# A two-layer adaLN block on one core: the loops of all stages but the attention written out at build time

## The edit

Every loop of an engine outside the attention becomes a loop of the program that builds the kernel: its body is emitted once for each turn, with the turn's number as a constant. `wait_alone`, which for a register value waits first for 1 and then for the register, waits once for the constant. The attention's own loop stays.

```diff
 def wait_alone(eng, sem, value):
+    if isinstance(value, int):
+        eng.wait_ge(sem, value)
+        return
     r = eng.to_reg(value)
     eng.wait_ge(sem, 1)
     eng.wait_ge(sem, r)
...
-                with dve.Fori(0, NG - 1) as g:
+                for g in range(0, NG - 1):
                     o.turn(g, LN_STEPS, LN_STEPS)
...
-            with eng.Fori(0, (TILES - HEAD) // 2) as i:
+            for i in range(0, (TILES - HEAD) // 2):
                 for u in range(2):
                     w = (HEAD + u) % 2
                     step(i * 2 + (HEAD + u), w, i + (HEAD + u) // 2)
...
-            with eng.Fori(1, NG - 1) as g:
+            for g in range(1, NG - 1):
                 for u in range(G):
                     step(g, u)
                     ahead(g, u)
```

More of the change, by code:

```diff
@@ L230, in _ @@
                 sp.nop().then_inc(q_out, 16)
-                with sp.Fori(0, NG) as g:
+                for g in range(0, NG):
                     sp.wait_ge(h_ready, g + 1)
@@ L333, in _ @@
                 act.wait_ge(w_in, W_IN)
-                with act.Fori(0, NG - 1) as g:
+                for g in range(0, NG - 1):
                     deviation(g + 1)
@@ L396, in _ @@
                 group(0, True)
-                with pe.Fori(1, NG - 1) as g:
+                for g in range(1, NG - 1):
                     group(g, True)
@@ L486, in _ @@
                 load(1)
-                with sp.Fori(2, NG) as g:
+                for g in range(2, NG):
                     load(g)
@@ L513, in _ @@
                 base(0)
-                with pool.Fori(0, NG - 1) as g:
+                for g in range(0, NG - 1):
                     add_h(g)
@@ L611, in _ @@
                 group(0, True)
-                with dve.Fori(1, NG - 1) as g:
+                for g in range(1, NG - 1):
                     group(g, True)
@@ L686, in _ @@
                 context(1)
-                with pe.Fori(0, NG - 2) as g:
+                for g in range(0, NG - 2):
                     context(g + 2)
@@ L750, in number @@
                                                 ids[:, bass.ds(g * G, G)].unsqueeze(2).to_broadcast([P, G, k.COLS]), ALU.mult).then_inc(numbered, 1)
-                with pool.Fori(0, NG // 2) as i:
+                for i in range(0, NG // 2):
                     for u in range(2):
@@ L793, in _ @@
                     place_tokens(u, u, True)
-                with pe.Fori(1, NG // 2) as i:
+                for i in range(1, NG // 2):
                     for u in range(2):
@@ L886, in _ @@
                     one_hot(u, u, True)
-                with dve.Fori(1, NG // 2) as i:
+                for i in range(1, NG // 2):
                     for u in range(2):
@@ L1137, in _ @@
                 gather(0, 1)
-                with pool.Fori(0, NG // 2 - 1) as i:
+                for i in range(0, NG // 2 - 1):
                     for u in range(2):
@@ L1850, in _ @@
                 load_attended(k, sp, 1)
-                with sp.Fori(0, NG - 2) as g:
+                for g in range(0, NG - 2):
                     sp.wait_ge(at_ready, g + 2)
```

## The computation

```python
h = _layernorm(x) * (1 + ca) + sa                  # layer 0
x = x + ga * _L0_attn_ref(h, ...)                  # linear attention: relu(q), relu(k), kv = k^T v
h = _layernorm(x) * (1 + cb) + sb
x = x + gb * _L0_ffn_ref(h, ...)                   # mixture of 8 experts, top 2, silu gate
h = _layernorm(x) * (1 + ca) + sa                  # layer 1
x = x + ga * _L1_attn_ref(h, Wqkv, Wo)             # softmax attention with rope, 16 heads of 16
h = _layernorm(x) * (1 + cb) + sb
x = x + gb * _L1_ffn_ref(h, w_q, keys, w_down, w_up)

# _L1_ffn_ref: product keys. Each token and head (8) takes one of 16384 rows of two tables.
q = (x @ w_q).reshape(b, n, 2, HEADS, DIM_KEY).transpose(2, 0, 1, 3, 4)
sim = jnp.einsum('pbnhd,hkpd->pbnhk', q, keys)
...                                                # best pair of keys: score and row index
h = jax.nn.gelu(jnp.einsum('bnd,bnhkd->bnhk', x, w_down[indices]), approximate=False)
return jnp.einsum('bnhk,bnhkd->bnd', h * jax.nn.relu(scores), w_up[indices])
```

## The kernel as it stood

| what | value |
|---|---|
| time, median of 3 runs | 2849.18 us (2843.46 to 2853.5) |
| the profiled execution: its time, its span | 2848.55 us, 2845.4 us |
| instructions in the span | 44051 |
| TensorE / VectorE / ScalarE / GpSimd busy | 2405.7 / 1947.2 / 1508.7 / 477.5 us |
| mean granted TensorE clock | 0.896 of full |
| queue 8, instructions | 101 packets, 1.65 MB |
| queue 14, instructions | 52 packets, 0.43 MB |

### One profiled run, no edit

The page is one execution under the profiler, slowest core; times in us unless marked ns, Lnnn a source line. Parts: engine busy times, 40 slices in busy tenths (PEclk is TensorE's granted clock), DMA queues, the critical chain, the costliest instruction groups (busy, mean ns, idle before and its releaser), DMA issues. The chain is left out here.

```text
span 2845.4 us, 44051 instructions
## 1 busy us (share of the span) xinstructions
PE 2405.7 (85%) x12378; PEld 1224.7 (43%) x12379; DVE 1947.2 (68%) x4510; ACT 1508.7 (53%) x1980; POOL 477.5 (17%) x468
## 2 busy tenths in 40 slices
PE   6968699999947748999999999999999999577777
PEld 2558666666624423333333333333333333255555
DVE  4647733333348948878878887888888785488786
ACT  1113111111112215878878887888888789454442
POOL 0013121111143110000000000000000000277675
PEclk8965589999968967999989999999999999889988
DMA  5146211111133351322231321322222230276665
GB/s 171 73 126 215 77 34 44 44 44 44 45 109 132 120 128 27 59 53 39 57 59 30 59 59 31 59 59 47 43 59 47 42 59 24 87 221 205 219 206 177
DMA packets 126115, 244.25 MB, mean 86 GB/s; under 512 B 28902, under 2 KB 69350, under 8 KB 119562
## 3 DMA queue, kind: packets, MB, share of 16 engines
q1 hardware_dynamic: 88682, 147.77, 20.9%
q0 software_dynamic: 27056, 85.09, 10.2%
q10 hardware_dynamic: 10224, 9.31, 1.0%
HBM read 187.67 MB, written 53.37 MB: 85 GB/s over the span
## 5 line engine op out<-in xcount | busy, mean ns | idle before, releaser
L1573 DVE TENSOR_REDUCE t_peak<-t_mx_ps 128x2 f32<-128x1024 f32 (+1 forms) x896 | 936.2, 1069 | 243.5 <-PE t_mx_ps L1670 236.5
L1633 ACT ACTIVATE t_p<-t_sT_ps 128x1024 f32<-128x1024 f32 x1024 | 992.7, 1022 | 156.6 <-PE t_sT_ps L1695 156.1
L1670 PE MATMUL t_mx_ps<-t_k,t_q 48*128 48x512 f32 x1792 | 516.1, 453 | 104.1 <-DVE t_peak L1573 84.8
L1706 PE MATMUL t_pv_ps<-t_p,t_v 128*32 128x512 f32 x4096 | 564.5, 624 | 0.7 <-ACT t_p L1633 0.6
L1695 PE MATMUL t_sT_ps<-t_q,t_k 50*128 50x512 f32 x2048 | 494.8, 455 | 9.2 <-DMA t_q<-t_negT 6.2
L1670 PEld LDWEIGHTS t_mx_ps<-t_k,t_q 48*128 48x128 f32 x1792 | 226.4, 195 | 325.9 <-DVE t_peak L1573 249.7
L1695 PEld LDWEIGHTS t_sT_ps<-t_q,t_k 50*128 50x128 f32 x2048 | 204.2, 190 | 374.6 <-ACT t_p L1633 327.3
L1870 POOL DMA_INDIRECT p_Y<-in_L_table_dram,p_sl x256 | 263.3, 1028 | 240.6 <-DVE p_sl L1955 166.5
L1542 POOL COPY t_v<-v 128x256 f32 (+1 forms) x32 | 12.8, 402 | 1268.6 <-PE t_pv_ps L1706 1268.6
L2135 PE MATMUL p_out_ps<-p_Y,p_diag 128*128 128x256 f32 x512 | 146.0, 449 | 65.9 <-ACT p_diag L2062 65.9
L1641 ACT ACTIVATE t_gain<-t_sT_ps 128x1024 f32<-128x1024 f32 x128 | 131.1, 1024 | 126.9 <-PE t_sT_ps L1670 126.8
(11 more groups left out here) (220 smaller groups left out, 2658.7 us busy)
## 6 DMA issues: line engine op xcount, KB each, us to landing
t_q<-qk_dram SPq DMA_DIRECT2D x192, 128.0 KB, 4.2
t_k<-qk_dram SPq DMA_DIRECT2D x192, 128.0 KB, 6.0
qk_dram<-c_parts SPq DMA_DIRECT2D x32, 512.0 KB, 3.9
ys_dram<-e_y ACTq DMA_DIRECT2D x71, 128.0 KB, 1.7
od_dram<-t_o SPq DMA_DIRECT2D x128, 64.0 KB
od<-od_dram SPq DMA_DIRECT2D x16, 512.0 KB, 6.6
t_kd<-kd_dram SPq DMA_DIRECT2D x192, 32.0 KB, 5.6
x_res<-in_L_attn_x_dram SPq DMA_DIRECT2D x1, 4096.0 KB, 21.2
```

What stands on the lines that cost most here:

```text
L1573: nc.vector.reduce_max(peak[:, w, at:at + count], mx_ps[:, 0:2, :] if count == 2 else mx_ps[:, 2:3, :], AX.X).then_inc(mx_read, 1)
L1633: nc.scalar.activation(probs[:, kt % 2, hf * 1024:(hf + 1) * 1024].rearrange("p (j n) -> p j n", n=512), sT_ps[:, slot], ACT.Exp).then_inc ...
L1670: return nc.tensor.matmul(to, q[half:half + ROWS, u, m * P:(m + 1) * P], keys[half:half + ROWS, u], start=True, stop=True)
L1706: mm = nc.tensor.matmul(pv_ps[j * VW:(j + 1) * VW, :], v[:, u, kt, :], probs[:, kt % 2, j * 512:(j + 1) * 512], start=(kt == 0), stop=(kt ...
```

## Measured

The kernel now needs 0.87% less time.

| what | before | after |
|---|---|---|
| time, median | 2850.95 us (11 runs, 2843.46 to 2863.97) | 2825.08 us (11 runs, 2810.51 to 2842.3) |
| ratio after/before | | 0.9913, 95% interval 0.9887 to 0.994 |
| profiled execution: time, span | 2848.55, 2845.4 us | 2842.3, 2840.5 us |
| instructions in the span | 44051 | 41519 |

A forecast was written before the change was run, and what follows sets the result against it. The prediction took GpSimd's gathers in the last stage as the limit once VectorE's late instructions go. Gains of 16.7 + 2 + 1, about 19 us, gave 2830 us, with 2817 to 2846 us in 8 cases of 10.

The forecast's parts named there:

- the main cause: Last stage, VectorE's loop: the jump target's instructions arrive late at five jumps back; written out, 36.6 us of idle should go.
- the term for the other stages: Stages other than the last: constant addresses and waits bring 1 us in total, as their loops show no such idle "issue".
- the sum: Whole kernel: 16.7 + 2 + 1, about 19 us gained, to 2830 us.
- only 16.7: Last stage: GpSimd's four long waits for VectorE's row numbers, 16.7 us, go; then GpSimd is the limit.
- 2 us for its own jump: Last stage, GpSimd's loop: its jump back costs some 0.7 us in a few turns, 2 us gained.
- should give nothing: Experts' stage: TensorE is busy for all of 140 us, so writing its loops out gains nothing.
- The way to the other side: Experts' 71 tiles: instruction fetch stalls TensorE 0.4 us each, 28 us lost, 2858 us; slower by over 0.3%: 0.08.

## Review

### Why the prediction was right, and where it missed

The prediction was 2830 us, 19 us less than before, in a range of 2817 to 2846 us; measured were 2825 us, 25 us less (17 to 32 us by the interval). The second timing of the same kernel gave 33 us. The direction, the main cause and the stage were right; the term for the other stages was far too small, 1 us instead of about 9. With that term right the sum would have been about 28 us, so part of the closeness to 25 is the luck of one timing.

**The main cause: VectorE's late instructions behind the jump back of its loop in the last stage.** The kernel before shows two idle stretches of 3.3 to 4.0 us that nothing released, at each of five jumps, 36.6 us in total. The prediction took them for instructions that arrive late. The trace bears this out: in each of the ten stretches, and in all eleven of two other kernels (one with everything but the last stage written out, one with two groups a turn), one packet of 8 KB on an instruction queue starts 1.2 to 2.1 us after VectorE's last work, and VectorE goes on 1.8 to 2.4 us after the packet's start. With only this one loop written out they were gone and the kernel was 16 us faster. With three turns of two groups instead of six turns of one, and every register kept, they fell to two stretches of 3.3 us, and the stage took 390.0 instead of 404.2 us. With longer code ahead of the same loop, the second stretch moved to another instruction. Together these show that here the jump costs and not the registers. The clock does not explain the gain of this stage: with two groups a turn it took 390.0 us at a mean granted clock of 0.88, with VectorE's loop written out 391.1 us at 0.90. In the Trainium skill, "Runtime: NRT & Kernel Launch", section "Instruction fetch mechanics", a taken branch whose target lies outside the two blocks of instructions held at the time waits for a fetch of the target's block. The traces agree: the packets are there at each late stretch, while VectorE's small loop in the application shows no such stretch, its groups take 14.5 us with or without a jump, and no instruction packet moved between 229 and 314 us.

**What of it lies on the path.** The prediction said that GpSimd, which issues 256 gathers at about 1.3 us each, turns the 36.6 us into only 16.7, plus 2 us for its own jump (with 1 us for the rest that adds up to 19.7, which it rounded to 19). Right in kind: its waits for row numbers between 2500 and 2775 us went from 18.5 to 1.2 us, and VectorE waits for the gathers instead, 16.3 us in place of 2.0. With all loops of this stage alone written out, the stage took 382.5 us, 21.7 us less, against the 19 predicted (16.7 + 2); the whole change gave 380.9 and 385.9 us. The 2 us for GpSimd's own jump had little behind them: of its 256 gathers only one had an idle time without a releaser of over 0.35 us, 0.67 us. The sum did not have that the gathers themselves took less, 263.3 us in all before and 257.0 and 261.0 after; why is open. And not all of the stage's gain is VectorE's. Its loop alone brought 13.1 us, TensorE's added 1.6 us, too little to tell from the spread of such a stage (380.9 and 385.9 us with the same code), and some 7 us came from ScalarE, GpSimd or SyncE, which were not told apart.

**The step that failed: "constant addresses and waits in the other stages I put at 1 us in total, since those loops show no idle 'issue' of that size".** The application gave 4.9 and 5.4 us, the experts 4.0 and 3.7, about 9 us together. The attention's first reduction came 12.3 and 10.4 us earlier, at 1033.5 and 1035.4 us instead of 1045.8, but the kernel before was late by 2 to 3 us in its profile: four kernels whose stages up to there ran as before had 1042.9 to 1044.2. In the application a group took 14.52 us in the loop and 13.77 us with constants, and halving VectorE's jumps left it at 14.52. So there it is the registers, 0.75 us a group. VectorE's own rows say the same: from one group to the next the 0.75 us are shared out over some ten distances between its operations, the largest 0.28 us, where a late jump would sit in one place. They make no "issue" row, because each is a few tenths of a us after a wait for a semaphore or in front of a wide operation. The rows of VectorE, before and then after, show where (start us, us, idle before):

```profile
235.30 1.23 DVE L581 TENSOR_TENSOR b_xn<-b_xn,mods 128x1024 f32<-128x1024 f32 x1 [1.78 <-ACT b_xn L627]
236.83 1.23 DVE L587 TENSOR_TENSOR b_h<-b_xn,mods 128x1024 f32<-128x1024 f32 x1 [0.31 <-DVE b_xn L581]
237.98 1.22 DVE L568 TENSOR_TENSOR b_xn<-b_xn,b_gamma 128x1024 f32<-128x1024 f32 x1
239.35 1.23 DVE L572 TENSOR_TENSOR x_res<-x_res,b_xn 128x1024 f32 x1 [0.15 <-DVE b_xn L568]
```

```profile
233.37 1.23 DVE L584 TENSOR_TENSOR b_xn<-b_xn,mods 128x1024 f32<-128x1024 f32 x1 [1.75 <-ACT b_xn L630]
234.63 1.23 DVE L590 TENSOR_TENSOR b_h<-b_xn,mods 128x1024 f32<-128x1024 f32 x1
235.77 1.22 DVE L571 TENSOR_TENSOR b_xn<-b_xn,b_gamma 128x1024 f32<-128x1024 f32 x1
237.02 1.22 DVE L575 TENSOR_TENSOR x_res<-x_res,b_xn 128x1024 f32<-128x1024 f32 x1
```

The two largest are here. From the first to the second operation it is 1.53 us before and 1.26 after, from the third to the fourth 1.37 and 1.25. Both of the later ones wait for the operation just before them, up to a value that depends on the group. Whether the wait or the address costs more was not separated.

**The experts' stage, where TensorE was busy for all of 140 us and writing its loops out "should give nothing".** This missed too, by 4 us in 71 tiles. The ends of matmuls are modelled, so a stretch at 100% can still hold gaps. The starts tell more. TensorE's first matmul of each tile, before and then after:

```profile
599.47 1.88 PE L969 MATMUL e_g_ps<-wg,e_xT 128*128 x4
605.30 1.98 PE L969 MATMUL e_g_ps<-wg,e_xT 128*128 x4
611.21 1.88 PE L969 MATMUL e_g_ps<-wg,e_xT 128*128 x4
```

```profile
604.21 1.88 PE L972 MATMUL e_g_ps<-wg,e_xT 128*128 x4
610.02 1.88 PE L972 MATMUL e_g_ps<-wg,e_xT 128*128 x4
```

Tiles took 5.83 and 5.91 us here in turn, two tiles being one turn of the loop; now each takes 5.81 or 5.82. No run changed the experts' loops alone, so the cause within them is argued from this pattern only.

**The way to the other side: the fetch of the written-out code stalls TensorE in the experts, 2858 us.** It did not. Between 391 and 790 us, in the experts, the kernel before fetched no instructions and the new one 22 packets, and the stage became 4 us shorter. Nor was it "several times as many instructions" that had to be fetched: the instruction queues moved 2.51 instead of 2.08 MB, since the last stage's code had been fetched again in each turn before.

**What the sum put at nothing: the attention.** It took 1426.1 and 1408.3 us in the two profiles of the new kernel against 1395.4, with the same code. The extra time goes along with the clock. The granted clock was at its lower level, 0.50 of full, for 156 us of the attention in the kernel before and for 214 and 173 us in the two profiles after. Over all eight profiles the attention's time rises with that sum, from 1395.8 us at 150 to 1426.1 us at 214, about 0.47 us for each us at the lower level, and the six between lie within 5 us of that line. The profile with only the last stage written out, in which everything up to the attention is as before, has 198 us and 1413.7 us, so such a spread comes without any change ahead of the attention.

On average little or nothing is given back there. What the seven profiles of changed kernels lost outside the attention and what their timings gained lie close: 24.0 and 24 us with only the last stage written out, 7.8 and 5 with all but that, 16.0 and 16 with VectorE's loop there, 15.6 and 13 with two groups a turn, 16.2 and 12 with VectorE's and TensorE's loops, 35.6 and 25, then 28.7 and 33 with everything. The timings are 2 us short on average, and the kernel before was late by about as much in its one profile.

What comes before each fall of the clock stands in the traces too. In the attention's own loop, which stayed, ten turns long, TensorE has nine late stretches, 19.2 us in all. The first of them, and the windows before it and behind it, in the kernel before (in the windows the clock is the number after GpSimd's):

```profile
1222.29 0.62 PE L1670 MATMUL t_mx_ps<-t_k,t_q 48*128 48x512 f32 x2 [2.18 <-issue]
...
1212.00:1222.00 10.00, 7.93 (x56) 2.73 (x54) 7.21 (x12) 7.60 (x9) 0.40 (x1) 1.00 0.02 5
1223.00:1232.00 9.00, 8.94 (x36) 3.29 (x36) 4.82 (x5) 4.90 (x5) 0.00 (x0) 0.50 0.62 130
```

All eight profiles have nine such stretches of 1.9 to 2.6 us, each with one packet of 16 KB on queue 8 that starts 2.6 to 3.1 us before TensorE goes on, and at each of the 72 the clock fell to its lower level, between 1.0 us before TensorE went on and 2.5 us after, for 3 to 24 us. Between 1100 and 2400 us it fell only three times elsewhere. So the jumps of the loop that was left seem to cost twice, in idle time and in clock. In the kernel before that is 19 us of idle time and 92 us at the lower level, and at 0.47 us each the latter would be some 43 us. This is an estimate from these rows; no run wrote that loop out.

The Trainium skill's "Perfetto Trace Analysis" says right at its top that matmul busy time is a bad metric for how close a kernel is to roofline, because matmuls are pipelined. The trace agrees in both places: in the attention, where TensorE's busy time grew by 26 us with the same number of matmuls, and in the experts, where a share of 100% hid 4 us.

### What to carry to other kernels

An idle stretch of "issue" at the head of each turn of a long loop, with a packet of an instruction queue in it or just before it, marks a jump whose instructions come late; it is worth writing out, or at least lengthening the turn, on the engine that others wait for. Follow such a label before you trust it: TensorE's 8.5 us of "issue" in the last stage were a wait for ScalarE, which waited for VectorE, and writing TensorE's loop out changed the stage by 1.6 us. Count the gain at the engine that runs out of slack next: 36.6 us on VectorE were 13 us of its stage. In small loops, look at the distance between starts of neighbouring operations that depend on each other and not at busy shares or "issue" rows, since waits and slices held in registers hide there.

### What the runs showed of the hardware

- A late stretch on VectorE lasted 3.2 to 4.1 us in every kernel that had one, and came once or twice at a jump depending on where the code lay: twice in a loop of one group, once in a loop of two groups. Each of the 21 had one 8 KB packet of instruction queue 14 in it, 1.8 to 2.4 us before VectorE went on.
- With constants the same dependent pair of VectorE operations started 1.26 us apart, with registers 1.53 us.
- Loops whose turns are short enough fetched nothing: no instruction packet between 391 and 790 us, where 34 turns of the experts' loops ran. Written-out code was fetched as it ran, 22 packets in the same stretch, and delayed nothing that shows.
- TensorE's clock fell to 0.50 of full at each of the nine late stretches of about 2 us in the attention's loop, in all eight profiles. It was there for 150 to 214 us of the attention, which took 1395 to 1426 us. Single executions of one kernel differ by up to 32 us (2810.51 to 2842.3), more than the change brings, and the longer ones have the lower mean clock: 0.909 and 0.893 in these two.
